# A two-layer-norm block: w_out prepared in finer pieces, its weights in two groups, and the joints cut in parts

### What does this kernel compute?

```python
# per core: x [2048 tokens, 2048], fp32
Bu = x @ (gamma * B).T                      # real and imaginary part, 256 states
h_t = A * h_(t-1) + Bu_t                    # the scan over time, complex
y = h_re @ C_re.T - h_im @ C_im.T + D * x
x1 = layernorm(x + y)
hn = rmsnorm(x1) * norm_w
ws(w) = clip(round(w / mean|w|), -1, 1) * mean|w|          # a mean over the whole matrix
aq(a) = round(a * 127 / max|a|) / (127 / max|a|)           # a maximum for each token
value, gate = split(aq(hn) @ ws(w_gv).T)    # w_gv [16384, 2048]
h2 = value * silu(gate)                     # [2048, 8192]
out = layernorm(x1 + (x1 + aq(h2) @ ws(w_out).T))          # w_out [2048, 8192]
```

### What does the change do?

Pieces of w_out are 256 columns of all four quadrants, contiguous in memory, and stand at six places of a step instead of three. Two of the six sums of |w_out| in a step run on VectorE. Ternary pieces and combined operands have two buffers each, and GpSimd combines after each piece (256 columns) instead of after two (512), and stores to two tensors: `wca` (products 1, 2, 6) and `wcb` (3, 7, 5, 4), loaded separately in stage 3. w_gv is stored so that each quarter is contiguous, and its |w| pass takes 256 pieces of 512 KB in 7 buffers instead of 128 of 1 MB in 3. At the hand-over the scales of the first 512 tokens are found ahead of the others, and the first rounded blocks alternate between two buffers. At the end the first half of the columns has its statistics taken earlier, and ScalarE and VectorE each apply one half, which are stored by separate DMAs.

```diff
--- before
+++ after
...
-    wg_h = nc.dram_tensor("wg", [UN, 128, 4096], F32, kind="ExternalInput").ap()
-    wo_h = nc.dram_tensor("wo", [32, 128, 4096], F32, kind="ExternalInput").ap()
+    wg_h = nc.dram_tensor("wg", [4 * UN, 128, 1024], F32, kind="ExternalInput").ap()
+    wo_h = nc.dram_tensor("wo", [128, 128, 1024], F32, kind="ExternalInput").ap()
...
-    wcs = nc.dram_tensor("wcs", [4, 2, 128, 8, 3584], F8, kind="Internal").ap()
+    wca = nc.dram_tensor("wca", [4, 2, 128, 8, 2, 768], F8, kind="Internal").ap()
+    wcb = nc.dram_tensor("wcb", [4, 2, 128, 8, 2, 1024], F8, kind="Internal").ap()
...
-    AB = [f32(45056 + 2048 * k, 2048) for k in range(3)]
+    AB = [f32(45056 + 1024 * k, 1024) for k in range(7)]
...
-    QW = f16(49664, 2048)
+    QW = [f16(49664 + 512 * k, 1024) for k in range(2)]
     SGW = f16(50688, 1024)
-    CMB = f8(51200, 3584)
-
-
-    WB = [f8(7168 * k, 28672).rearrange("p (m o n) -> p m o n", m=8, o=7) for k in range(2)]
+    CMB = [f8(51200 + 448 * k, 1792) for k in range(2)]
+
+
+    WA = [f8(7168 * k, 12288).rearrange("p (m c o n) -> p m c o n", m=8, c=2, o=3) for k in range(2)]
+    WBB = [f8(7168 * k + 3072, 16384).rearrange("p (m c o n) -> p m c o n", m=8, c=2, o=4) for k in range(2)]
+    MOVA, MOVB = {1: 0, 2: 1, 6: 2}, {3: 0, 7: 1, 5: 2, 4: 3}
...
-    TF = f32(45056, 2048)
+    TF = [f32(45056, 2048), f32(43008, 2048)]
...
     def wpos(j, place):
 
         if j < 22:
-            first = j * 6 + place * 2
-            return [("sum", k) for k in range(first, min(first + 2, NWA))]
+            k = j * 6 + place
+            return [("sum", k)] if k < NWA else []
         if 23 <= j < 63:
             lo, hi = (j - 23) * NWA // 40, (j - 22) * NWA // 40
-            cut = [lo, hi - 2, hi - 1, hi]
-            return [("item", k) for k in range(cut[place], cut[place + 1])]
+            places = (0, 2, 3, 5) if hi - lo == 4 else (0, 2, 5)
+            return [("item", lo + places.index(place))] if place in places else []
         return []
 
-    WORDER = [one for j in range(UN) for place in range(3) for one in wpos(j, place)]
+    WORDER = [one for j in range(UN) for place in range(6) for one in wpos(j, place)]
...
             for qd in range(4):
-                if j >= 0 and qd == 1:
-                    for _ in wpos(j, 0) + wpos(j, 1):
+                for place in ((), (0, 1, 2), (3,), (4,))[qd]:
+                    if j >= 0 and wpos(j, place):
                         woload(i)
                         i += 1
                 s.wait_ge(*when("sg", 4 * (j + 1) + qd))
                 wgload(4 * (j + 1) + qd + 3)
-            if j >= 0:
-                for _ in wpos(j, 2):
-                    woload(i)
-                    i += 1
+            if j >= 0 and wpos(j, 5):
+                woload(i)
+                i += 1
+
+        def waload(n):
+            s.dma_start(out=WA[n % 2].rearrange("p m c o n -> p m (c o n)"),
+                        in_=wca[n % 8 // 2, n % 2].rearrange("p m c n -> p m (c n)")).then_inc(
+                *landed(f"d_wa{n % 2}", "wa", n))
 
         def wbload(n):
-            kq, du = n % 8 // 2, n % 2
-            for g in range(2):
-                s.dma_start(out=WB[n % 2][:, 4 * g:4 * g + 4].rearrange("p m o n -> p m (o n)"),
-                            in_=wcs[kq, du][:, 4 * g:4 * g + 4, :]).then_inc(
-                    *landed(f"d_wb{n % 2}", "wb", n))
+            s.dma_start(out=WBB[n % 2].rearrange("p m c o n -> p m (c o n)"),
+                        in_=wcb[n % 8 // 2, n % 2].rearrange("p m c n -> p m (c n)")).then_inc(
+                *landed(f"d_wb{n % 2}", "wb", n))
...
         s.wait_ge(*when("mm", UN - 1, 2))
+        waload(0)
         wbload(0)
-        s.wait_ge(*when("mm", UN - 1, 4))
+        s.wait_ge(*when("mm", UN - 1, 3))
+        waload(1)
         wbload(1)
         s.wait_ge(*when("h2st", UN - 1, 0))
         s.wait_ge(*when("h2st", UN - 1, 1))
-        s.wait_ge(*when("am2t"))
-        for i in range(4):
-            s.dma_start(out=Z[i], in_=x1sp[i]).then_inc(*landed(f"d_z{i}", "z1", 0, i))
         for i in range(3, 7):
             s.wait_ge(*when("q2", i - 3))
             hrload(i)
+        s.wait_ge(*when("am2t", 1))
...
+            if n + 2 < 32:
+                s.wait_ge(*when("om", n, 2))
+                s.wait_ge(*when("om", n, 6))
+                waload(n + 2)
             for i in range(7 + n * 2, 9 + n * 2):
                 if i < 64:
                     s.wait_ge(*when("q2", i - 3))
                     hrload(i)
         for i in range(4):
-            s.wait_ge(*when("out", 3, i))
+            for half in range(2):
+                s.wait_ge(*when("fin" if half == 0 else "finb", 3, i))
+                s.dma_start(out=out_h[(12 + i) * 128:(13 + i) * 128, half * 1024:(half + 1) * 1024],
+                            in_=Z[i][:, half * 1024:(half + 1) * 1024]).then_inc(*landed("d_oh", "oh"))
+        for i in range(4):
+            s.wait_ge(*when("out", 2, i))
+        s.wait_ge(*when("oh"))
...
         def combine(k):
 
-            q11, q12, q21, q22 = (QW[:, 512 * i:512 * (i + 1)] for i in range(4))
-            cm = [CMB[:, 512 * i:512 * (i + 1)] for i in range(7)]
-            g.wait_ge(*when("wadd", 2 * k + 1))
-            if k:
-                g.wait_ge(*when("wc", k - 1))
-            g.tensor_copy(cm[0], q11, saturate=False).then_inc(*did("pool"))
-            g.tensor_tensor(cm[4], q12, q11, OP.subtract, saturate=False).then_inc(*did("pool"))
-            g.tensor_tensor(cm[3], q22, q12, OP.subtract, saturate=False).then_inc(*did("pool", "cmbA", k))
+            q11, q12, q21, q22 = (QW[k % 2][:, 256 * i:256 * (i + 1)] for i in range(4))
+            y11, y21, t2_, y22, t3_, t1_, t4_ = (CMB[k % 2][:, 256 * i:256 * (i + 1)] for i in range(7))
+            g.wait_ge(*when("wadd", k))
+            if k >= 2:
+                g.wait_ge(*when("wc", k - 2))
+            g.tensor_tensor(t1_, q12, q11, OP.subtract, saturate=False).then_inc(*did("pool"))
+            g.tensor_copy(y11, q11, saturate=False).then_inc(*did("pool"))
+            g.tensor_tensor(t3_, q22, q12, OP.subtract, saturate=False).then_inc(*did("pool"))
             g.wait_ge(*own("pool"))
-            g.tensor_tensor(cm[5], q22, cm[4], OP.subtract, saturate=False).then_inc(*did("pool"))
-            g.tensor_copy(cm[1], q21, saturate=False).then_inc(*did("pool"))
-            g.tensor_copy(cm[2], q22, saturate=False).then_inc(*did("pool"))
+            g.tensor_tensor(t2_, q22, t1_, OP.subtract, saturate=False).then_inc(*did("pool"))
+            g.tensor_copy(y21, q21, saturate=False).then_inc(*did("pool"))
+            g.tensor_copy(y22, q22, saturate=False).then_inc(*did("pool"))
             g.wait_ge(*own("pool"))
-            g.tensor_tensor(cm[6], q21, cm[5], OP.subtract, saturate=False).then_inc(*did("pool", "cmb", k))
+            g.tensor_tensor(t4_, q21, t2_, OP.subtract, saturate=False).then_inc(*did("pool", "cmb", k))
             g.wait_ge(*own("pool"))
-            mm, du = k // 2, k % 2
-            g.dma_start(out=wcs[mm // 8, du][:, mm % 8, :], in_=CMB).then_inc(*landed("d_wc", "wc", k))
+            mm, du, ch = k // 4, k // 2 % 2, k % 2
+            g.dma_start(out=wca[mm // 8, du][:, mm % 8, ch, :], in_=CMB[k % 2][:, 0:768]).then_inc(
+                *landed(f"d_wc{k % 2}"))
+            g.dma_start(out=wcb[mm // 8, du][:, mm % 8, ch, :], in_=CMB[k % 2][:, 768:1792]).then_inc(
+                *landed(f"d_wc{k % 2}", "wc", k))
...
         for j in range(UN + 1):
             if j:
-                combine_at(j - 1, 2)
+                combine_at(j - 1, 5)
                 h2store(j - 1, 0)
             if j < UN:
                 combine_at(j, 0)
             if j:
                 h2store(j - 1, 1)
             if j < UN:
-                combine_at(j, 1)
-
-        for c in range(NC):
+                combine_at(j, 2)
+                combine_at(j, 3)
...
-                a.activation(AB[n % 3], AB[n % 3], AF.Abs, accum_out=slots[:, n:n + 1]).then_inc(
+                a.activation(AB[n % 7], AB[n % 7], AF.Abs, accum_out=slots[:, n:n + 1]).then_inc(
...
-                half = k % 2
                 if k == 0:
                     a.wait_ge(*when("thw"))
                 if k >= 2:
-                    a.wait_ge(*when("cmb" if half else "cmbA", k // 2 - 1))
-                a.activation(QW[:, half * 1024:(half + 1) * 1024], raw, AF.Sign, bias=nthw).then_inc(*did("act"))
+                    a.wait_ge(*when("cmb", k - 2))
+                a.activation(QW[k % 2], raw, AF.Sign, bias=nthw).then_inc(*did("act"))
...
-            wplace(j, 1)
+            wplace(j, 2)
             sign(j + 1, 1)
             a.wait_ge(*when("g11", j))
             a.activation(BS1[j % 2], BS1[j % 2], AF.Silu).then_inc(*did("act", "silu11", j))
+            wplace(j, 3)
             sign(j + 1, 2)
             a.wait_ge(*when("mm", j, 5))
             if j:
                 a.wait_ge(*when("h2", j - 1, 1))
```

(248 more changed lines are left out.)

55 lines of the change are left out of this document (20 added, 35 removed), and 6 rows, old and new, of the table SEMS.

### What did one profiled run look like?

How to read it: one execution, slowest core, us unless ns; L and a number is a source line. 1 busy time by engine, 2 the same in 40 slices (tenths; PEclk the granted TensorE clock), 3 DMA queues, 4 the chain that set the end, 5 groups by cost and what they waited for, 6 DMA issues and landing times.

```text
span 3279.2 us, 37339 instructions; the slowest of 8 cores (3249.7 to 3279.2 us)
## 1 busy us (share of the span) xinstructions
PE 2620.8 (80%) x11812; PEld 1188.6 (36%) x11812; DVE 2170.5 (66%) x2392; ACT 1753.4 (53%) x1834; POOL 847.2 (26%) x724
## 2 busy tenths in 40 slices
PE   2444442199999999899898998989499988979985
PEld 1222221044444444343343443434244433434432
DVE  1734737166666567787787787877667875867854
ACT  3455455677877767777777777777211121121111
POOL 3224222000000004556555666555100000000000
PEclk9766766599999999999999999999799999989998
DMA  9899887977777755555565656555635565464462
GB/s 258 264 291 285 273 288 233 298 228 221 232 233 236 226 172 181 187 187 189 189 192 188 188 179 190 186 184 188 213 129 200 204 223 193 189 236 187 172 245 96
DMA packets 137089, 692.87 MB, mean 211 GB/s; under 512 B 17088, under 2 KB 17344, under 8 KB 103488
## 3 DMA queue, kind: packets, MB, share of 16 engines
q1 hardware_dynamic: 114768, 577.23, 54.5%
q0 software_dynamic: 22128, 113.26, 10.1%
HBM read 598.15 MB, written 96.47 MB: 212 GB/s over the span
## 4 chain that ended last, share of the span: by engine, by line
PE 41%; DVE 21%; DMA 14%; ACT 10%; issue 9%; POOL 2%; SPq 1%; DVEq 1%; ACTq 0%; POOLq 0%
PE ps L697 23%; PE ps L762 15%; DMA arena<-wg 5%; DMA arena<-wo 5%; DMA arena<-wcs 2%; ACT arena L515 2%; ACT arena L512 2%; DMA out<-arena 2%; PE ps L664 2%; DVE arena L971 1%; ACT arena L565 1%; DVE arena L1145 1%; DVE arena L1162 1%; DVE arena L1037 1%; DVE arena L884 1%
## 5 line engine op out<-in xcount | busy, mean ns | idle before, releaser
L697 PE MATMUL ps<-arena 128*128 128x512 f16 x7168 | 1581.8, 383 | 108.8 <-ACT arena L565 99.2
L697 PEld LDWEIGHTS ps<-arena 128*128 128x128 f16 x7168 | 703.2, 99 | 986.7 <-issue 170.0
L762 PE MATMUL ps<-arena 128*128 128x512 fp8e4 x3584 | 796.9, 385 | 95.1 <-DMA arena<-wcs 43.1
L762 PEld LDWEIGHTS ps<-arena 128*128 128x128 f16 x3584 | 352.9, 99 | 541.3 <-issue 137.6
L580 ACT ACTIVATE arena<-arena 128x2048 f16<-128x2048 f32 x64 | 122.2, 1910 | 540.8 <-DVE arena L1105 540.8
L971 DVE TENSOR_TENSOR arena<-arena 128x1024 f16<-128x1024 f16 x256 | 224.3, 876 | 275.4 <-ACT arena L515 275.3
L1145 DVE TENSOR_TENSOR arena<-arena,ps 128x1024 f32<-128x1024 f32 x192 | 234.5, 1221 | 176.3 <-PE ps L762 165.3
L512 ACT ACTIVATE arena<-arena 128x1024 f16<-128x1024 f32 x256 | 291.3, 1138 | 46.1 <-DVE arena L982 32.6
L407 ACT ACTIVATE arena<-arena 128x2048 f32<-128x2048 f32 x128 | 243.9, 1907 | 117.1 <-DMA arena<-wg 117.0
L374 POOL DMA_DIRECT2D h2sp<-arena x128 | 92.2, 721 | 807.3 <-DVE arena L1021 757.2
L515 ACT ACTIVATE arena<-arena 128x1024 f16<-128x1024 f32 x256 | 290.2, 1134 | 0.0
(11 more groups left out here) (154 smaller groups left out, 2823.9 us busy)
## 6 DMA issues: line engine op xcount, KB each, us to landing
arena<-wg SPq DMA_DIRECT2D x128, 1024.0 KB, 8.0
arena<-wg SPq DMA_DIRECT2D x256, 512.0 KB, 4.5
arena<-wo SPq DMA_DIRECT2D x256, 512.0 KB, 4.7
arena<-wcs SPq DMA_DIRECT2D x64, 1792.0 KB, 11.9
h2sp<-arena POOLq DMA_DIRECT2D x128, 256.0 KB, 5.3
arena<-h2sp SPq DMA_DIRECT2D x64, 512.0 KB, 12.4
wcs<-arena POOLq DMA_DIRECT2D x64, 448.0 KB, 4.7
x1sp<-arena POOLq DMA_DIRECT2D x16, 1024.0 KB, 12.3
```

Of the source, the lines that this page charges most:

```text
L697: r = t.matmul(dst[:, u * 512:(u + 1) * 512], lhs(j, p)[:, kt * 128:(kt + 1) * 128], operand(OPS[p], u)[:, kt * 512:(kt + 1) * 512], start ...
L762: r = t.matmul(dst[:, u * 512:(u + 1) * 512], x_[:, (mm * 2 + u) * 128:(mm * 2 + u + 1) * 128], WB[n % 2][:, mm, OPS[p], :], start=(mm == ...
```

### What were the times without the change?

| | before |
|---|---|
| median of 3 runs, us | 3298.68 (3284.73 to 3576.47) |
| profiled execution, us | 3280.76, span of its slowest core 3279.2 |
| TensorE busy | 2620.8 us, 80% of the span |
| VectorE / ScalarE / GpSimd busy | 66% / 53% / 26% |
| DMA, first 540 us and 580 to 620 us | 0.69 to 0.92 and 1.00 of the 16 engines |
| DMA, stage 2 and stage 3 | 0.56 to 0.70 and 0.55 |

### What was predicted before the run?

The prediction took TensorE to bound stages 2 and 3, idle mostly at a few named waits. Its gains, 60 + 38 + 15 + 10 = 123 us, gave 3176 us, with 3120 to 3230 us in 8 of 10 cases.

### What happened to the run time?

Run time went down by 2.8%.

The changed kernel takes 3198.93 us (3195.85 to 3202.83, four runs) against 3284.73 to 3298.68 us before (three runs) on the same chip; the ratio is 0.9722, 95% interval 0.9702 to 0.9742. That is inside the range and 23 us above the time forecast. Some executions of every kernel here are disturbed and several per cent longer; they are left out of all ratios and times given from here on.

What follows compares the result with a forecast made beforehand.

Steps and rivals of the forecast that it cites:

- Stage 2, forecast 60 us: TensorE's 99.2 us of waits for ScalarE's copy: two buffers and a combination after each piece, plus eased sums, save 60 us.
- Combined weights in stage 3, forecast 38 us: Stage 3: of 43.1 us of waits for combined weights, 38 us go, as product 1 needs only the first group.
- Hand-over, forecast 15 us: Hand-over, about 38 us idle: rounds of multiply, round and subtract overlap and first scales come early, saving 15 us.
- end, forecast 10: After the last product: the last 33 us become about 10 us shorter.
- The sum of |w_gv|, forecast 0: TensorE's 90.3 us wait for this sum stays, with 28 MB left at a saturated DMA share: 0 us gained.
- The way to the other side: Stage 2: GpSimd fills its 26 us step, ScalarE and TensorE wait 3 us in 40 steps; about 3330 us, no separate chance.
- The whole sum, forecast 123 us: Whole kernel: gains of 60, 38, 15 and 10 us add to 123 us, giving 3176 us.

### Why was the prediction right, and where its sum was wrong?

**The main cause.** The kernel became 2.8% faster mainly because ScalarE holds TensorE up less in stage 2: the waits for its copy of a product fell from 99.2 to 50.1 us, and the stage shrank by 63 of the 80 us between the profiled executions. Two parts of the change are shown to be needed for this. GpSimd combines each piece of w_out at once: with two pieces combined together again, and all else as changed, the kernel took 3246 to 3254 us in place of 3199, and the steps that make ternary w_out 1134.7 us in place of 1074.5 (1116.9 before the change). And two sums in six run on VectorE: with these back on ScalarE the kernel took 3210 and 3220 us, and the steps that sum w_out 570.0 us in place of 552.1 (572.7 before).

**Stage 2, forecast 60 us, measured 63: right in size, the reason partly off.** The prediction took 60 us from the 99.2 us of waits for ScalarE's copy: about 20 in the steps that sum w_out, and most of what it read as 73 in the steps that make ternary w_out. The trace of the kernel before has 16.9 and 82.3 us there. In the sums the whole 16.9 went; in the other steps 32.2 of the 82.3, not most of it. That the total fits has some luck in it: about 11 us of the 63 are busy time of TensorE, which the prediction did not count. Its granted clock in the steps that make ternary w_out rose from 0.97 to 0.99. Before the change it was 1.00 ahead of a wait of 7.5 us that ended at 2301.6 and 0.50, the lower of its two levels, in the 4.4 us behind it; the longest of these waits is now 3.7 us.

The prediction named as the cause that the ternary piece has one buffer, and as the remedy two buffers and a combination after each piece; the combination is what counted. The kernel before already had room for two pieces, in the halves of one buffer, but GpSimd began only when both were there; what was new is that each goes free by itself. Combining in pairs made ScalarE stand 149.7 us for GpSimd again in place of 13.7, with both new buffers in place. And what is left of the wait has another origin: in the steps that make ternary w_out ScalarE now stands 154.1 us for VectorE's product ahead of a Silu, 29.4 before, and 42 of TensorE's remaining 50.1 us follow on that. So a good part of ScalarE's standing only changed its name.

**Combined weights in stage 3, forecast 38 us, measured none: the step that failed.** The prediction said the 43.1 us of waits for combined weights fall nearly whole, since the first product needs only a group loaded a step ahead. They did fall, all of them, and the rest of stage 3 still takes 825 us in place of 824: TensorE's waits for VectorE's additions rose from 23.5 to 75.8 us, 67.0 of it after the hand-over. The weights had been the last of several loads to land in three bursts, in which 4 MB of output stores, 4 MB of residual reloads, the weights and h2 share full DMA engines and the reloads stand at the head of the load queue. With the weights early, h2 was last, and VectorE, then TensorE, waited three times for 14.3 to 14.6 us. With the reloads moved one to two steps later the kernel took 3155 to 3158 us, and stage 3 from its first to its last product 835.7 us in place of 879.8. With them only on another queue it took 3182 to 3198 us, and these products 861.5. The Trainium skill, page "DMA: Bandwidth & Descriptors", section "Issuing engines are not separate DMA queues", says that DMAs started from several engines run on the same 16 DMA engines and interleave. By that rule another queue relieves nothing of the volume, and the run agrees: the three waits fell to 8.2 to 10.5 us, not to zero. That they fell at all is because h2 no longer stood in the queue behind the reloads.

**Hand-over, forecast 15 us, measured 10; end, forecast 10, measured 6.** The changes of waits point the way that was forecast, but both terms were too large, and no run took these parts back. In the hand-over TensorE's wait for the first rounded blocks fell from 11.7 to 9.7 us, and a wait between the first products, 12.4 us before, is 8.8 after: there VectorE now does three blocks of the next operand ahead of the addition that TensorE waits for. At the end the four tiles still pass VectorE one after another at up to 4.8 us each.

**The sum of |w_gv|, forecast 0, measured 3: right.** With contiguous pieces of 512 KB all transfers of the first 541 us ran at 276 GB/s, with pieces of 1 MB at 275, and the wait for the sum is 86.4 us where it was 90.3.

**The way to the other side did not come about.** The prediction's strongest rival was that GpSimd fills its step and ScalarE and TensorE wait for it, 3 us in each of 40 steps, for 3330 us. (Its terms do not give that time: 120 us on 3299 are 3419, unless most of the 99.2 us of waits already there are taken off.) GpSimd's busy time in these steps did rise, from 637 to 848 us, 79% of them, but ScalarE stands for it only 14 us. This hangs on room for a second piece: when ScalarE had to wait until the piece just before was combined, it stood 403.7 us for GpSimd and the kernel took 3415 to 3421 us.

**The whole sum, forecast 123 us, measured 80 in the profiled executions.** The forecast missed by 23 us and not by 43 because it counted from 3298.68 us, while the profiled execution of the kernel before took 3280.76. That is luck and not mechanism.

### What carries over to other kernels?

When a wait for a transfer is to go by loading that one operand earlier, look at all that moves in the same stretch and at what each queue stands for: if the engines are full, the next load becomes the last, and the wait returns under the name of another engine. Removing one engine's wait inside a chain can do the same. Move what is not urgent out of the burst first. And where two engines hand work to each other through a buffer, the size of the unit that frees it counts as much as the number of buffers.

### What did the runs show of the hardware?

The same GpSimd operation takes very different times: in the changed kernel a subtraction on 128x256 (L378) took 0.67 us at 1980.95 and 1.66 us at 1996.62. The seven operations of a piece take 5.3 us in the mean (759, 429, 806, 894, 864, 729 and 807 ns). The Trainium skill, page "SBUF — State Buffer", section "SBUF: two separate sides", says that GpSimd and VectorE contend for a pair of ports that one holds for a whole instruction; the times fit that: the long one began at 1996.62, inside a VectorE operation of two inputs (1995.70 to 1997.75). VectorE pays too: its maximum over 128x2048 (L1088) took 1.23 us in the mean in the steps that sum w_out, where GpSimd combines nothing, and 2.09 us in the steps that make ternary w_out. No run here isolates the ports as the cause.

```profile
1980.95 0.67 POOL L378 TENSOR_TENSOR arena<-arena 128x256 fp8e4<-128x256 f16 x1
...
1996.62 1.66 POOL L378 TENSOR_TENSOR arena<-arena 128x256 fp8e4<-128x256 f16 x1
```

Not expected either was what room for a single piece only costs: with ScalarE held until the piece before was combined, it stood 390 us longer for GpSimd and the kernel took about 219 us longer.
